# A decoder layer on one core: the weight split and the second half of the values move to the last step of an attention turn

## The chip, the cores and the metric

The kernel runs as one program on one core of a Trainium2 chip. The metric is the device time of the whole program in microseconds. The time before is the median of three runs.

## The reference

The reference is one pre-norm decoder layer on 2 sequences of 1024 tokens of width 256. What the change touches is its first part, causal self-attention with 16 heads of 64:

```python
q = jnp.einsum('bse,hed->bhsd', x, Wq) + bq[None, :, None, :]
k = jnp.einsum('bse,hed->bhsd', x, Wk) + bk[None, :, None, :]
v = jnp.einsum('bse,hed->bhsd', x, Wv) + bv[None, :, None, :]
scores = jnp.einsum('bhsd,bhtd->bhst', q, k) / jnp.sqrt(jnp.float32(DH))
scores = jnp.where(causal[None, None, :, :], scores, -jnp.inf)
attn = jax.nn.softmax(scores, axis=-1)
out = jnp.einsum('bhst,bhtd->bhsd', attn, v)
...
x = x + attention(layernorm(x)); x = x + cross_attention(...); x = x + mixture_of_experts(...)
```

Cross-attention against 154 context rows and a feed-forward part with one shared and eight routed experts follow. The change doesn't touch them.

## The kernel before, in words

Every float32 product is computed in split form: each operand is kept as a rounded high part and a remainder (low part), and TensorE adds up two or three products of the parts.

Self-attention is cut into 16 **turns**: for each of 8 pairs of heads (p = 0 to 7) one turn for batch b = 0 and then one for b = 1. The turns (1 to 6) are in a loop whose body is turn (p, 1) followed by turn (p+1, 0); the other turns are written out. A turn has 16 **steps** (s = 0 to 15). Step s treats head s % 2 of the pair and query tile s // 2 of 128 rows. Every engine walks through the same steps in the order written out in its own `turn` function; semaphores tie the engines together, and each engine's queue is strictly in order.

In step s of a turn:

- TensorE computes the scores two steps ahead (`scores`, L1503 and L1506, into `sc`); at steps 14 and 15 these are steps 0 and 1 of the next turn. It then does a unit of "weights times values" when one is due (`weigh_values`, L1522), turns the probabilities P of step s by transposes into the two PSUM banks `tp` (L1551), and does one slot of the next turn's projections (`project`, L1450, or the transposes of the values, L1480, into the bank `acc[1]`).
- VectorE takes the row maximum of the scores two steps ahead (`row_max`, L843), adds a finished output unit (`take_output`, L861), and writes the remainder of the turned P (`low_probabilities`, L852), which frees the `tp` bank for the next transposes. Behind that comes `value_parts` (L837 a cast, L838 a subtraction), which splits half of the next turn's values from `acc[1]`: the first half at step 10, the second at step 14.
- ScalarE copies a finished unit's other half (`lower_output`, L1236), writes the high part of the turned P (`high_probabilities`, L1229), takes the exponential of the step two ahead (`softmax`, L1221, with a read of its accumulator), and copies a projection out (`take_projection`, L1193).
- GpSimd splits q and k (`parts`), scales a finished turn at step 8 (`scale_turn`, L696), and does the low part of the weight split.

At steps 12 to 15 a turn has two transposed groups of up to four tiles a step, one for each `tp` bank. The last two output units of a turn (units 6 and 7) are done in steps 0 and 1 of the next turn (`UNIT_BEHIND`). TensorE starts unit 7 only when VectorE has added up unit 6 (`o_taken`), since both use `acc[0]`. On VectorE a turn begins with `invert_sums` (L867, a reciprocal) and the copy of the next three biases (L874, 128x3), ahead of the row maximum of step 2 and `take_output` of unit 6.

The **weight split** is done once for a pair, in the turns with b = 0 of p = 0 to 6: at `SPLIT_AT`, 13, ScalarE copies the 128x768 weights of the next pair to their high part (`weights_high`, L1179), and GpSimd subtracts (`weights_low`, L656). TensorE waits for the result (`w_lo_ready`) at the first projection slot of the following turn, in its step 1. The DMAs that load the weights are issued by SyncE at the start of the turn, behind the store of an earlier turn's output.

The order written out for VectorE in a turn, before:

```python
low_probabilities(it, s)
if next_turn and s in SLOT_OF:
    value_parts(it + 1, 1 - b, (SLOTS if behind else FIRST_SLOTS)[SLOT_OF[s]])
```

Of the kernel before, what the change touches and what calls it, by code (L numbers as in the profile page):

```python
# [63 lines left out]
def decoder_layer(nc, x, ctx, mask, wq, wk, wv, bq, bk, bv, wo, bo, w_out, b_out,  # L64
# [30 lines left out]
    with ExitStack() as stack:  # L95
# [232 lines left out]
        STEPS = 2 * TB  # L328
# [11 lines left out]
        SLOTS = [("q", 0, 0), ("q", 1, 1), ("k", 0, 2), ("k", 1, 3), ("v", 0, 4), ("turn", 0, 0), ("v", 1, 5), ("turn", 1, 1)]  # L340
        FIRST_SLOTS = [SLOTS[0], ("k", 0, 1), ("q", 1, 2), SLOTS[3]] + SLOTS[4:]
        UNITS, QK, HALVES = 6, 4, 2
        SLOT_OF = {s: i for i, s in enumerate((1, 2, 5, 6, 9, 10, 13, 14))}
        SPLIT_AT = 13
        SCALE_AT = 8
        PV_UNITS = TB
        PREP = NB + 2
# [257 lines left out]
        def _(pool):  # L605
# [48 lines left out]
            def weights_low(p):  # L654
                pool.wait_ge(w_hi_ready, p + 1)
                pool.tensor_tensor(w_pair_lo, w_pair, w_pair_hi.bitcast(F32), ALU.subtract).then_inc(w_lo_ready, 1)  # L656
                pool.wait_ge(w_lo_ready, p + 1)
                pool.sem_inc(parts_begun, 1)
# [33 lines left out]
            def scale_turn(t, b):  # L692

                pool.wait_ge(inv_in, t * 32 + 32)
                pool.wait_ge(o_taken, t * PV_UNITS + PV_UNITS + FREE)
                pool.tensor_tensor(o_turn[b], o_turn[b], inv_b[b], ALU.mult).then_inc(o_scaled, 1)  # L696
                pool.wait_ge(o_scaled, t + 1 + FREE_2)
                pool.sem_inc(parts_begun, 1)

            def turn(p, b, next_turn, next_pair, behind):  # L700
                it = p * NB + b
                for s in range(STEPS):
                    if next_turn and s in SLOT_OF:
                        parts(it + 1, 1 - b, (SLOTS if behind else FIRST_SLOTS)[SLOT_OF[s]])
                    if behind and s == SCALE_AT:
                        scale_turn(it - 1, 1 - b)
                    if s == SPLIT_AT and next_pair and b == 0:
                        weights_low(p + 1)
# [50 lines left out]
        def _(v):  # L759
# [39 lines left out]
            def stage1_tile(t):  # L799
                normalize(t + 2)  # L800
                v.wait_ge(xT_hi_ready, t + 1)
                low_part(t, stage1_bank(t)).then_inc(xT_ready, 1)
                if t == 1:
                    take_biases()
                if t == 4:
                    statistics(2)
                    statistics(3)
# [21 lines left out]
            def value_parts(t, b, slot):  # L829

                what, half, k = slot
                if what != "turn":
                    return
                v.wait_ge(v_turned, t * HALVES + k + 1)
                new = acc[1][:].rearrange("p (j h d) -> p j h d", j=4, h=2)
                at = v_parts[b][:, half * 4:half * 4 + 4, :].rearrange("p j (g d) -> p j g d", d=DH)
                step(v.tensor_copy(at[:, :, 0::3, :], new))  # L837
                v.tensor_tensor(at[:, :, 1:3, :], new, at[:, :, 0::3, :].bitcast(F32), ALU.subtract).then_inc(v_taken, 1)  # L838

            def row_max(it, s):  # L840
                n = (s // 2 + 1) * P
                v.wait_ge(scores_done, it * STEPS + s + 1)
                v.tensor_reduce(neg_max[:, s % 2:s % 2 + 1], sc[:, (s % 2) * 1024:(s % 2) * 1024 + n], AX.X, ALU.max,  # L843
                                negate=True).then_inc(max_done, 1)

            def low_probabilities(it, s):

                i, h = s // 2, s % 2
                for k, t0, m in chunks[s]:
                    v.wait_ge(hi_taken[k], it * FILLS + fills[s][k])  # L850
                    at = slice(i % 2 * P, (i % 2 + 1) * P)
                    v.tensor_tensor(probT_lo[h][:, t0:t0 + m, at], tp[k][:, 0:m * P].rearrange("p (a b) -> p a b", b=P),  # L852
                                    probT_hi[h][:, t0:t0 + m, at].bitcast(F32), ALU.subtract).then_inc(turned_taken[k], 1)

            def take_output(it, b, n):

                own, _ = unit_rows(n)
                v.wait_ge(o_low_done, it * PV_UNITS + n + 1)
                if n == 0:
                    v.wait_ge(o_stored, it * 16 - 16 + 16 * FREE_2)  # L860
                v.tensor_tensor(o_turn[b][own, n // 2 * 2 * P:(n // 2 + 1) * 2 * P], acc[0][own, 0:2 * P], o_low[own, :],  # L861
                                ALU.add).then_inc(o_taken, 1)

            def invert_sums(it, b):

                v.wait_ge(exp_done, it * STEPS + STEPS)
                v.reciprocal(row_inv[b], row_sum[b]).then_inc(inv_ready, 1)  # L867

            def turn(p, b, next_turn, next_pair, behind):
                it = p * NB + b  # L870
                if behind:
                    invert_sums(it - 1, 1 - b)
                if next_turn:
                    v.tensor_copy(bias_now[:].unsqueeze(2), bias_qkv[:, :, ds(p + b, 1)])  # L874
                for s in range(STEPS):
                    if s + 2 < STEPS:
                        row_max(it, s + 2)
                    elif next_turn:
                        row_max(it + 1, s + 2 - STEPS)
                    if behind and s in UNIT_BEHIND:  # L880
                        take_output(it - 1, 1 - b, UNIT_BEHIND[s])
                    if s in UNIT_OF:
                        take_output(it, b, UNIT_OF[s])
                    low_probabilities(it, s)
                    if next_turn and s in SLOT_OF:
                        value_parts(it + 1, 1 - b, (SLOTS if behind else FIRST_SLOTS)[SLOT_OF[s]])
                    if not next_turn and s in CONTEXT_AT:
                        context_low(0, CONTEXT_AT[s])
                    if not behind and s in TILE_OF:
                        stage1_tile(TILE_OF[s])  # L890
# [9 lines left out]
            def context_low(b, h):  # L900
                v.wait_ge(ctxT_copied, b + 1)
                v.wait_ge(ctx_hi_ready, b * UH + h + 1)
                v.scalar_tensor_tensor(ctx_lo[b][:, :, h, :], ctxT[:, b, :, :], in_head[:, h:h + 1],
                                       ctx_hi[b][:, :, h, :].bitcast(F32), ALU.mult, ALU.subtract).then_inc(ctx_ready, 1)
# [108 lines left out]
            def counted_tiles(first, end):  # L1013
                with v.Fori(first, end) as j:
                    step.loop(j, 2 * (1 + NQ + 4 + 4))
                    yield j
                step.end(end - first)
            attention(turn, counted_loop)
            invert_sums(TURNS - 1, 1)
            take_output(TURNS - 1, 1, UNIT_BEHIND[0])  # L1020
# [150 lines left out]
        def _(act):  # L1171
# [66 lines left out]
            def take_prepared(piece):  # L1238

                act.wait_ge(prep_turned, piece + 1)  # L1240
                if piece < NB:
                    turned_ctx = acc[1][:, 0:C * K2].rearrange("p (c k) -> p c k", c=C)
                    for r, of_half in enumerate(half_rows):
                        for rows in half_rows:
                            i = act.activation(ctxT[rows, piece, r::2, :], turned_ctx[of_half], ACT.Copy)
                elif piece == NB:
                    i = act.activation(w_outT[:].rearrange("p c d -> p (c d)"), acc[1][:], ACT.Copy)
                else:
                    i = act.activation(b1T[:], acc[1][:, 0:(NE + 1) * FJ], ACT.Copy)
                i.then_inc(ctxT_copied, 1)  # L1250
# [10 lines left out]
            def turn(p, b, next_turn, next_pair, behind):  # L1261
                it = p * NB + b
                for s in range(STEPS):
# [20 lines left out]
                    if not next_turn and s in PREP_AT:  # L1284
                        take_prepared(PREP_AT[s])
                    if s == SPLIT_AT and next_pair and b == 0:
                        act.wait_ge(proj_done, (it + 2) * UNITS)
# [495 lines left out]
```

## Time and profile before

| what | value |
|---|---|
| time, median of 3 runs (lowest to highest) | 1357.69 us (1356.84 to 1359.8) |
| time of the profiled execution | 1361.29 us |
| its span | 1359.6 us |
| TensorE busy in the span | 1269.5 us (93%) |
| VectorE busy | 1035.6 us (76%) |
| ScalarE busy | 852.3 us (63%) |
| GpSimd busy | 501.3 us (37%) |
| mean granted TensorE clock | 0.978 |

In the profile PE is a TensorE matmul, PEld its weight load, DVE is VectorE, ACT ScalarE, POOL GpSimd, SP SyncE. L852 is line 852 of the kernel before. A row of the timeline has the start in the span, the duration (both us), engine, line, operation, output and input with their sizes, the number of instructions that the row merges, and in brackets the idle time before it with what ended it. Instructions of an in-order engine overlap a little in the records: the next one starts up to 0.1 us ahead of the end of the one before. So a cost in a queue is best read from start to start. The self-attention turns lie between about 40 and 680 us.

### The profile page before, as it was taken

How to read it: one execution, taken by the hardware profiler on the slowest of the kernel's cores; microseconds unless marked ns; L12 is line 12 of the kernel's file. 1: busy time of each engine (PE TensorE's matmuls, PEld its weight loads, DVE VectorE, ACT ScalarE, POOL GpSimd, SP SyncE). 2: the span in 40 equal slices, each digit the busy share in tenths (PEclk: the TensorE clock that was granted, in tenths of full speed). 3: DMA queues.
4: the chain of work that ended last, by engine and by line, in shares of the span. 5: the costliest groups of instructions: out<-in, count | busy, mean ns of one | idle time of the engine just before them, and what ended most of it. 6: DMA issues, size and time to landing. Idle time of an engine off the chain costs nothing.

```text
span 1359.6 us, 28612 instructions
## 1 busy us (share of the span) xinstructions
PE 1269.5 (93%) x9118; PEld 1143.2 (84%) x9118; DVE 1035.6 (76%) x2124; ACT 852.3 (63%) x1950; POOL 501.3 (37%) x537
## 2 busy tenths in 40 slices
PE   5899999999999999999889999999698999999997
PEld 3688888888888888888768888888697999999997
DVE  7677787777778777777767777777666888888878
ACT  4577777777777777777744454444334666666651
POOL 4546677656667765665011000001270000000035
PEclk9899999999999999999999999999698999999999
DMA  6301010011101001100431111101426667666745
GB/s 184 112 16 44 17 43 24 23 43 31 43 15 43 27 20 43 32 30 19 129 114 44 44 44 47 44 25 43 143 101 209 223 224 218 213 218 217 229 133 148
DMA packets 120267, 122.99 MB, mean 90 GB/s; under 512 B 20482, under 2 KB 109078, under 8 KB 120086
## 3 DMA queue, kind: packets, MB, share of 16 engines
q1 hardware_dynamic: 116374, 111.81, 26.6%
q0 software_dynamic: 3840, 10.49, 2.4%
q8 instruction: 30, 0.49, 0.2%
q14 instruction: 23, 0.19, 0.0%
HBM read 93.31 MB, written 28.97 MB: 90 GB/s over the span
## 4 chain that ended last, share of the span: by engine, by line
PE 76%; DVE 8%; ACT 7%; issue 3%; POOL 3%; DMA 2%; DVEq 0%; ACTq 0%; SPq 0%; POOLq 0%
PE sc L1619 11%; PE acc L1726 11%; PE acc L1522 11%; PE acc L1450 9%; PE sc L1503 8%; PE tp L1551 8%; PE acc L1575 4%; PE acc L1699 3%; POOL x_sorted L747 2%; PE sc L1604 2%; ACT arena L1221 2%; PE tp L1679 2%; ACT arena_r L1229 2%; DVE arena_r L852 1%; PE sc L1607 1%
## 5 line engine op out<-in xcount | busy, mean ns | idle before, releaser
L843 DVE TENSOR_REDUCE arena<-sc 128x1 f32<-128x128 f32 (+7 forms) x256 | 191.8, 749 | 73.7 <-PE sc L1506 73.6
L852 DVE TENSOR_TENSOR arena_r<-tp,arena_r 128x512 fp32r<-128x512 f32 (+3 forms) x384 | 201.1, 551 | 42.0 <-ACT arena_r L1229 36.6
L1221 ACT ACTIVATE arena<-sc,arena 128x128 f32<-128x128 f32 (+7 forms) x256 | 190.3, 743 | 29.7 <-DVE arena L843 29.7
L1229 ACT ACTIVATE arena_r<-tp 128x512 fp32r<-128x512 f32 (+3 forms) x384 | 176.5, 492 | 38.3 <-PE tp L1551 32.2
L1503 PE MATMUL sc<-arena_r 128*128 128x512 f32 (+3 forms) x768 | 195.3, 363 | 3.7 <-ACT arena L1221 3.7
L1366 ACT ACTIVATE arena<-sc,b1T 128x256 f32<-128x256 f32 x248 | 104.0, 471 | 148.1 <-PE sc L1619 137.7
L1726 PE MATMUL acc<-arena_r 128*128 128x256 f32 x1488 | 188.5, 287 | 8.7 <-DVE arena_r L1048 8.7
L1726 PEld LDWEIGHTS acc<-arena_r 128*128 128x128 f32 x1488 | 183.4, 195 | 8.8 <-issue 8.8
L1522 PE MATMUL acc<-arena_r 128*128 128x256 f32 (+1 forms) x1280 | 177.5, 286 | 14.0 <-DVE arena_r L852 7.9
L1551 PE MATMUL tp<-ident,arena 128*128 128x128 f32 x1152 | 177.7, 280 | 11.4 <-DVE arena_r L852 11.4
L1522 PEld LDWEIGHTS acc<-arena_r 128*128 128x128 f32 x1280 | 162.4, 192 | 18.1 <-DVE arena_r L852 9.2
L687 POOL TENSOR_TENSOR arena_r<-wo_sb,arena_r 64x512 fp32r<-64x512 f32 x120 | 154.1, 1284 | 8.3
L1503 PEld LDWEIGHTS sc<-arena_r 128*128 128x128 f32 x768 | 133.9, 192 | 23.8 <-ACT arena L1221 4.5
L1551 PEld LDWEIGHTS tp<-ident,arena 128*128 128x128 f32 x1152 | 123.8, 142 | 19.0 <-DVE arena_r L852 16.1
L672 POOL CAST arena_r<-wo_sb 64x512 fp32r<-64x512 f32 x120 | 73.0, 608 | 180.3 <-ACT wo_sb L1193 163.6
L1619 PE MATMUL sc<-arena_r 128*128 128x256 f32 x1104 | 136.9, 284 | 0.0
L1619 PEld LDWEIGHTS sc<-arena_r 128*128 128x128 f32 x1104 | 134.8, 193 | 0.0
L754 POOL DMA_INDIRECT context<-y_sorted,dest x16 | 16.2, 1011 | 292.0 <-DMA y_sorted<-arena 287.4
L1450 PE MATMUL acc<-xT_hi,arena_r 128*128 128x512 f32 x384 | 116.6, 426 | 3.1 <-POOL arena_r L656 2.0
L1236 ACT ACTIVATE arena<-acc 64x256 f32<-64x256 f32 x128 | 48.4, 378 | 69.4 <-PE acc L1522 67.0
L1087 DVE TENSOR_TENSOR arena_r<-arena,arena_r 128x512 fp32r<-128x512 f32 x124 | 86.2, 696 | 4.3
L861 DVE TENSOR_TENSOR x_sb<-acc,arena 64x256 f32<-64x256 f32 x128 | 53.8, 421 | 44.3 <-ACT arena L1236 41.2
(200 smaller groups left out, 2334.4 us busy)
## 6 DMA issues: line engine op xcount, KB each, us to landing
arena<-in_L_ffn_exp_w_dram SPq DMA_DIRECT2D x23, 1024.0 KB, 5.6
arena<-in_L_ffn_exp_w_dram SPq DMA_DIRECT2D x46, 512.0 KB, 3.8
x_sb<-row_inverses SPq DMA_DIRECT2D x32, 256.0 KB, 3.8
attention_out<-x_sb SPq DMA_DIRECT2D x16, 512.0 KB, 2.7
arena<-attention_out SPq DMA_DIRECT2D x16, 512.0 KB, 4.0
x_sorted<-zero_rows SPq DMA_DIRECT2D x46, 128.0 KB, 1.9
arena<-x_sorted SPq DMA_DIRECT2D x23, 256.0 KB, 3.6
y_sorted<-arena SPq DMA_DIRECT2D x23, 256.0 KB, 5.5
```

Source lines behind the costliest of these rows:

```text
L687: i = pool.tensor_tensor(lo[h][other[h], at], new[own[h], :], hi[h][own[h], at].bitcast(F32), ALU.subtract)
L843: v.tensor_reduce(neg_max[:, s % 2:s % 2 + 1], sc[:, (s % 2) * 1024:(s % 2) * 1024 + n], AX.X, ALU.max, negate=True).then_inc(max_done, 1)
L852: v.tensor_tensor(probT_lo[h][:, t0:t0 + m, at], tp[k][:, 0:m * P].rearrange("p (a b) -> p a b", b=P), probT_hi[h][:, t0:t0 + m, at].bitca ...
L1221: act.activation(prob[s % 2][:, 0:n], sc[:, (s % 2) * 1024:(s % 2) * 1024 + n], ACT.Exp, bias=neg_max[:, s % 2:s % 2 + 1], accum_out=row_s ...
L1229: act.activation(probT_hi[h][:, t0:t0 + m, i % 2 * P:(i % 2 + 1) * P], tp[k][:, 0:m * P].rearrange("p (a b) -> p a b", b=P), ACT.Copy).the ...
L1366: y = act.activation(h_raw[k % 2][:, i, :], sc[:, k * 512 + i * BLK:k * 512 + (i + 1) * BLK], ACT.Gelu, bias=b1T[:, ds(first_bias + 2 * k ...
L1450: mm = pe.matmul(bank[:], w[:, kind, c, :], x[:, c, tokens], start=(i == 0), stop=(i == len(terms) - 1))
L1503: pe.matmul(sc[:, at + n0:at + n0 + w], q_parts[b][h][:, i * P:(i + 1) * P], k[b][h][:, n0:n0 + w], start=(r == 0), stop=(r == 1 and not l ...
L1522: mm = pe.matmul(acc[0][:, cols], v_parts[b][:, r, h * P:(h + 1) * P], part[h][:, r, cols], start=(r == 0 and part is probT_hi), stop=(r = ...
L1551: tr = pe.transpose(tp[k][:, r * P:(r + 1) * P], prob[h][:, (t0 + r) * P:(t0 + r + 1) * P], ident[:])
L1619: mm = pe.matmul(sc[:, k * BLK:(k + 1) * BLK], w[:, c, at], x(c), start=(i == 0), stop=(i == len(terms) - 1))
L1726: mm = pe.matmul(acc[tt][:, 0:D], h[:, k, rows], w[:, k, :], start=(k == 0 and i == 0), stop=(k == FJ - 1 and i == 2))
```

## The change

`SPLIT_AT` goes from 13 to 15, for ScalarE and GpSimd both. VectorE no longer takes the steps of its two `value_parts` from the list of slots, but from a table of its own: step 10 for the first half, as before, and step 15 in place of 14 for the second.

```diff
-        SPLIT_AT = 13
+        SPLIT_AT = STEPS - 1
+        VALUES_AT = {0: 10, 1: STEPS - 1}
...
                     low_probabilities(it, s)
-                    if next_turn and s in SLOT_OF:
-                        value_parts(it + 1, 1 - b, (SLOTS if behind else FIRST_SLOTS)[SLOT_OF[s]])
+                    for half in range(2):
+                        if next_turn and s == VALUES_AT[half]:
+                            value_parts(it + 1, 1 - b, ("turn", half, half))
```

## Rows read from the trace of the kernel before

**Rows 1.** The page: busy time of TensorE, and the chain that ended last by engine.
```profile
PE 1269.5 (93%) x9118; PEld 1143.2 (84%) x9118; DVE 1035.6 (76%) x2124; ACT 852.3 (63%) x1950; POOL 501.3 (37%) x537
...
PE 76%; DVE 8%; ACT 7%; issue 3%; POOL 3%; DMA 2%; DVEq 0%; ACTq 0%; SPq 0%; POOLq 0%
```

**Rows 2.** The timeline around the end of a turn without a weight split.
```profile
514.78 1.10 ACT L1229 ACTIVATE arena_r<-tp 128x512 fp32r<-128x512 f32 x2
...
515.43 1.29 DVE L852 TENSOR_TENSOR arena_r<-tp,arena_r 128x512 fp32r<-128x512 f32 x2 [0.91 <-ACT arena_r L1229]
...
516.18 1.26 PE L1551 MATMUL tp<-ident,arena 128*128 128x128 f32 x8 [0.31 <-DVE arena_r L852]
516.64 0.68 DVE L837 CAST arena_r<-acc 128x512 fp32r<-128x512 f32 x1
...
516.87 1.20 ACT L1229 ACTIVATE arena_r<-tp 128x512 fp32r<-128x512 f32 x2 [0.64 <-PE tp L1551]
...
517.96 0.28 DVE L843 TENSOR_REDUCE arena<-sc 128x1 f32<-128x128 f32 x1
518.16 1.28 DVE L852 TENSOR_TENSOR arena_r<-tp,arena_r 128x512 fp32r<-128x512 f32 x2
518.27 0.37 ACT L1221 ACTIVATE arena<-sc,arena 128x128 f32<-128x128 f32 x1 [0.20 <-DVE arena L843]
518.54 0.19 ACT L1221 ACTIVATION_READ_ACCUMULATOR arena<-sc,arena 128x1 f32 x1
519.36 0.24 DVE L867 RECIPROCAL arena<-arena 128x16 f32<-128x16 f32 x1
...
519.51 0.10 DVE L874 COPY bias_now<-bias_qkv 128x3 f32 x1
519.53 0.41 DVE L843 TENSOR_REDUCE arena<-sc 128x1 f32<-128x256 f32 x1
...
519.69 0.38 ACT L1236 ACTIVATE arena<-acc 64x256 f32<-64x256 f32 x1 [0.95 <-PE acc L1522]
...
520.10 0.42 DVE L861 TENSOR_TENSOR x_sb<-acc,arena 64x256 f32<-64x256 f32 x1 [0.16 <-ACT arena L1236]
```

**Rows 3.** The timeline around the end of a turn with a weight split.
```profile
553.96 0.86 ACT L1179 ACTIVATE arena_r<-wo_sb 128x768 fp32r<-128x768 f32 x1
...
554.70 1.10 ACT L1229 ACTIVATE arena_r<-tp 128x512 fp32r<-128x512 f32 x2
...
554.90 1.82 POOL L656 TENSOR_TENSOR arena_r<-wo_sb,arena_r 128x768 fp32r<-128x768 f32 x1 [1.80 <-ACT arena_r L1179]
...
560.01 0.42 DVE L861 TENSOR_TENSOR x_sb<-acc,arena 64x256 f32<-64x256 f32 x1 [0.15 <-ACT arena L1236]
...
560.48 2.11 PE L1522 MATMUL acc<-arena_r 128*128 128x256 f32 x16 [0.47 <-DVE x_sb L861]
...
562.48 1.17 PE L1450 MATMUL acc<-xT_hi,arena_r 128*128 128x512 f32 x4
```

**Rows 4.** VectorE and GpSimd in the timeline of the prelude.
```profile
11.39 0.35 POOL L645 IOTA route<- 128x128 f32 x1
11.40 0.37 DVE L781 COPY bias_now<-bias_qkv 128x3 f32<-128x3 f32 x1
...
13.05 1.80 POOL L656 TENSOR_TENSOR arena_r<-wo_sb,arena_r 128x768 fp32r<-128x768 f32 x1
13.08 1.92 DVE L796 TENSOR_SCALAR arena<-x_sb,mean_var,rstd 128x256 f32<-128x256 f32 x1
```

**Rows 5.** Two lines by themselves: count, then duration in ns (min/median/max).
```profile
L796 DVE TENSOR_SCALAR arena<-x_sb,mean_var,rstd x16: 393/411/1918, 8.1 to 45.6; 128x256 f32<-128x256 f32 x16
```
```profile
L874 DVE COPY bias_now<-bias_qkv x15: 101/102/155, 40.2 to 598.4; 128x3 f32 x12, 128x3 f32<-128x3 f32 x3
```

**Rows 6.** The timeline at the start of the last turn.
```profile
637.43 0.14 PEld L1419 LDWEIGHTS acc<-ident,arena 128*128 128x128 f32 x1
...
638.73 2.09 PE L1522 MATMUL acc<-arena_r 128*128 128x256 f32 x16
```

## The prediction

> **What bounds the kernel now.** I read the page first: TensorE is busy 93% of the span, and the chain that ended last runs through it for 76%, with 8% on VectorE and 7% on ScalarE [rows 1]. So inside a turn only what makes TensorE stand still counts. The chain in order of time then shows where that is: at the end of every turn it leaves TensorE twice. The timeline of one turn end without a split [rows 2] and one with it [rows 3] shows both places. There are 15 such turn ends with a next turn behind them, 7 of them with a split.
>
> *First gap.* ScalarE writes the high part of step 14 (L1229, 514.78), VectorE its remainder (L852, 515.43), and only that frees the first `tp` bank for step 15's transposes (L1551, 516.18) [rows 2]. Where there is a split, L1179 sits ahead of L1229 on ScalarE: 553.96 to 554.70 from start to start, 0.74 us [rows 3], and everything down this chain is 0.74 us later.
>
> *Second gap.* TensorE finishes unit 6, ScalarE copies half of it (L1236, 519.69), VectorE adds (L861, 520.10), and then unit 7 may start: L861 ends at 560.43 and TensorE, idle for 0.47 us, starts at 560.48 [rows 3]. VectorE stood idle for only 0.16 us ahead of L861, and from L852 at 515.43 until then it has no other pause: remainder 14, values, row maximum, remainder 15, reciprocal, copy, row maximum [rows 2]. So L861 has 0.16 us of slack against VectorE's own queue. Behind unit 7 TensorE's work follows almost without a pause, so a later L861 is a later turn.
>
> **The change part by part.** The two moves are nearly independent; a turn end has the one or both.
>
> *The split leaves step 13.* In the 7 turns with a split, L1229 of step 14 starts 0.74 us earlier [rows 3]. TensorE can use this: step 15's transposes waited for L852 only. Gain 0.74 x 7 = 5.2 us, if nothing else is later.
>
> *The values go from step 14 to step 15.* They cost VectorE 1.32 us of queue (L837 at 516.64 to L843 at 517.96) wherever they stand [rows 2]. Taken out of step 14, they leave room: the row maximum (0.20 us start to start, 517.96 to 518.16) comes at 516.64, and VectorE is free at 516.84. But remainder 15 can't start then: its high part starts on ScalarE at 516.87, since it waits for the transposes, and remainder 14 followed its high part by 0.65 us (514.78 to 515.43), so remainder 15 starts at 516.87 + 0.65 = 517.52. VectorE idles 0.68 us. In the old order the values filled exactly this hole; now they are paid behind it. Onwards: remainder 15 takes 1.20 us (518.16 to 519.36), so values at 518.72, reciprocal at 520.04, copy at 520.19, row maximum of step 2 at 520.21 (spacings of rows 2), and L861 behind it, at some 0.33 us (its 0.41 us less the usual 0.08 us of overlap): 520.55, in place of 520.10. Unit 7 is later by **0.45 us** at each turn end. What covered the values is gone, and nothing new hides them. The later `v_taken` itself costs nothing within the turns: the values are done at 520.04, and the projection that reuses the bank comes behind unit 7 (at 562.48 with a split [rows 3]).
>
> *The split arrives at step 15.* ScalarE had a hole of 0.95 us ahead of L1236 [rows 2]. There L1179 (0.86 us [rows 3]) goes. With the 0.74 us gained, the high part of step 15 starts near 556.05, the exponential L1221 some 1.1 us later (1.20 us less the overlap [rows 2]), and L1179 behind its accumulator read, which starts 0.27 us on [rows 2], near 557.5, to end near 558.4. L1236 is due near 558.85, so ScalarE pays nothing, with 0.4 us to spare. GpSimd's L656 followed L1179's end by 0.08 us and takes 1.82 us [rows 3]: now 558.45 to 560.25. TensorE wants `w_lo_ready` only behind unit 7, at 562.48 before, so that wait is still covered by over 2 us. Nothing is queued behind L656 on GpSimd until q is projected. The split issues no DMA, and the loads that wait for `w_lo_ready` on SyncE wait for the split of the pair before, a turn earlier. `inv_ready` is later by 0.7 us and is used in step 2, behind unit 7.
>
> *But L656 now runs beside the start of the turn on VectorE.* The bias copy L874 would come at about 520.19 - 514.78 + 553.96 = 559.4, in the middle of L656. The trace has this meeting in another place: L796, a VectorE instruction from SBUF to SBUF that takes 0.41 us, started 0.03 us behind GpSimd's L656 in the prelude and took 1.92 us, ending 0.15 us behind it [rows 4, 5]. The same three-column copy (L781) took 0.37 us when it started with a 0.35 us GpSimd instruction, and 0.10 us as L874, at turn starts, where GpSimd is idle [rows 4, 5]. In the old place L656 ran beside L852 and L837, which read PSUM and show no lengthening: L852 takes 1.29 us in a turn end with no L656 too [rows 2]. So I take the copy to wait until L656 ends. Then it ends near 560.25, give or take 0.15 us, the row maximum starts with that end, and L861 comes 0.33 us later, at 560.3 to 560.6, against 560.01 before [rows 3]. I take the middle: **0.45 us later** than before, in place of the 0.3 us earlier (0.45 - 0.74) of the two moves without this meeting.
>
> The Trainium skill (SBUF — State Buffer, Who interferes with whom) has a rule for it: GpSimd's only SBUF port pair is VectorE's second, a copy in a two-port mode takes it as an exclusive lock, and whoever started first holds it for the whole instruction. The 1.92 us of rows 4 agree with that. Read so, the rule makes the copy wait as I take it, and L837, which has its source in PSUM, not; without it the sum would be the second case below.
>
> *The last boundary* (into turn 15) differs. TensorE there does transposes into `acc[1]` (L1419 at 637.43) in step 0, and they wait for all values. This boundary's values are done at 636.66 + 1.40 = 638.06 by the same working, so L1419 starts near 638.12, 0.69 us later, and unit 7 behind it (638.73 [rows 6]) too.
>
> **Sum.** 7 turn ends with a split at +0.45, 7 without at +0.45, the last at +0.69: 6.3 + 0.7 = **+7.0 us**. The profiled execution took 1361.29 us for a span of 1359.6; 7.0 us are 0.51%. The runs' median is 1357.69, 3.6 us below the profiled one, and the turns repeat the same way in any run, so 1364.7.
>
> **Bounds.** With the copy's wait ending early or late, 7 x 0.3 to 7 x 0.6 in place of 7 x 0.45: +6.0 to +8.0. The 0.45 us of the values can be off by 0.1 us in 14 places: 1.4 us either way. With the runs' own spread this gives 1362 to 1367.5.
>
> **The rivals.**
>
> 1. *The three-column copy does not wait for L656.* For: L781 is a single case, against a GpSimd instruction that only writes, and an L796 at other times overlapped GpSimd work at its usual 0.41 us. Against: 1.92 us beside this very L656. Then a turn end with a split gains 0.29 us: 7 x -0.29 + 7 x 0.45 + 0.69 = +1.8 us, **1359.5**.
> 2. *Faster: remainder 15 starts as soon as VectorE is free.* If the high part of step 15 were ready at 516.84, VectorE would have no hole, the values would merely change places, and the move would cost 0. The splits then give 7 x -0.74 = -5.2 us, **1352.5**. It takes a copy that doesn't wait as well. This decides from the point where the values cost under 5.2 / 15 = 0.35 us a turn end. Against: the transposes of step 15 wait for remainder 14 in both orders [rows 2].
> 3. *Slower still: the split does not fit into ScalarE's hole, or L656 holds up more than the copy.* 0.4 us of spare time is little, and the loop's own instructions lie there. 0.3 us more at 7 ends: +9.1 us, **1366.8**.
> 4. *The change does nothing that counts*, because other waits have as much slack as I gave to L861: near **1357.7**. The 0.16 us of idle time speaks against it.
>
> **How the numbers follow.** My forecast 0.60, rival 1 0.17, rival 2 0.07, rival 3 0.11, rival 4 0.05. 0.2% are 2.7 us, about what a measurement of this kernel can tell from no change. Faster: rival 2 and a little of rivals 1 and 4, 0.09. Same: most of rivals 1 and 4, 0.17. Slower: the rest, 0.74. The predicted time is 1364.7. The likeliest case alone spans 1362 to 1367.5; to leave no more than 2 in 10 out the range goes down to rival 1: 1359 to 1367.5.
>
> **What would show it.** In the new timeline: L1229 of step 14 right behind L1193 in every turn, the step 14 gap on TensorE shorter by 0.7 us at splits; VectorE idle for about 0.7 us ahead of remainder 15; L837 behind it; L861 with no idle time ahead of it, and TensorE idle for 0.9 to 1.1 us ahead of unit 7 where it was 0.47 [rows 3]. At the 7 splits L874 takes some 0.8 us in place of 0.10, ending with L656. An L874 of 0.10 us beside L656 would make rival 1 right; an L852 of step 15 at 516.9 by this timeline, rival 2; an L1236 that starts behind L1179 with TensorE long done, rival 3.

## The result and the profile after

The changed kernel takes 1373.16 us (median of 4 runs, 1370.53 to 1375.16), against 1358.74 us (1356.84 to 1361.15) for the kernel before, whose three runs of the table above got a fourth: a ratio of 1.0104, 95% interval 1.0079 to 1.0129, or 14.4 us slower. The direction was forecast; the forecast size, 7.0 us, is half of what came. The profiled execution took 1372.95 us for a span of 1371.2 us. Below the edited lines its line numbers are one or two higher: L852 of before is L853, L861 L862, L867 L868, L874 L875, L1179 L1181, L1229 L1231, L656 L657, L1522 L1524, L1551 L1553, L1450 L1452.

The page of the changed kernel, in the rows that answer to [rows 1]:

```profile
PE 1274.4 (93%) x9118; PEld 1147.7 (84%) x9118; DVE 1042.2 (76%) x2124; ACT 852.7 (62%) x1950; POOL 500.8 (37%) x537
...
PE 73%; DVE 10%; ACT 7%; issue 4%; POOL 3%; DMA 2%; DVEq 0%; SPq 0%; ACTq 0%; POOLq 0%
```

TensorE does the same 9118 matmuls and is busy 4.9 us longer for them; VectorE is busy 6.6 us longer for the same 2124 instructions. Work got slower, not only later.

The timeline around the end of a turn without a split, to be read against [rows 2]:

```profile
524.39 1.10 ACT L1231 ACTIVATE arena_r<-tp 128x512 fp32r<-128x512 f32 x2
...
526.25 0.28 DVE L844 TENSOR_REDUCE arena<-sc 128x1 f32<-128x128 f32 x1
...
527.11 1.29 DVE L853 TENSOR_TENSOR arena_r<-tp,arena_r 128x512 fp32r<-128x512 f32 x2 [0.58 <-ACT arena_r L1231]
...
528.32 0.68 DVE L838 CAST arena_r<-acc 128x512 fp32r<-128x512 f32 x1
...
530.15 0.40 DVE L862 TENSOR_TENSOR x_sb<-acc,arena 64x256 f32<-64x256 f32 x1
...
530.79 2.08 PE L1524 MATMUL acc<-arena_r 128*128 128x256 f32 x16 [1.08 <-DVE arena_r L853]
```

VectorE idles 0.58 us ahead of remainder 15 (L853), the values (L838) stand behind it, and L862 has no idle time ahead of it any more. From L1231 to L862 it is 5.76 us, where [rows 2] have 5.32: 0.44 us later.

The same around the end of a turn with a split, against [rows 3]:

```profile
564.03 1.10 ACT L1231 ACTIVATE arena_r<-tp 128x512 fp32r<-128x512 f32 x2
...
567.55 0.84 ACT L1181 ACTIVATE arena_r<-wo_sb 128x768 fp32r<-128x768 f32 x1
...
568.47 1.82 POOL L657 TENSOR_TENSOR arena_r<-wo_sb,arena_r 128x768 fp32r<-128x768 f32 x1 [5.33 <-ACT arena_r L1181]
...
569.43 0.88 DVE L875 COPY bias_now<-bias_qkv 128x3 f32<-128x3 f32 x1
570.23 0.41 DVE L844 TENSOR_REDUCE arena<-sc 128x1 f32<-128x256 f32 x1
570.56 0.40 DVE L862 TENSOR_TENSOR x_sb<-acc,arena 64x256 f32<-64x256 f32 x1
...
571.02 3.12 PE L1524 MATMUL acc<-arena_r 128*128 128x256 f32 x16 [1.68 <-DVE x_sb L862]
...
574.02 1.68 PE L1452 MATMUL acc<-xT_hi,arena_r 128*128 128x512 f32 x4
```

The bias copy takes 0.88 us and ends at 570.31, with the GpSimd subtraction (570.29). TensorE pauses for 1.68 us. And then what the prediction had not: the 16 matmuls of unit 7 take 3.12 us where they took 2.11 [rows 3], and the next four 1.68 us where they took 1.17.

The windows of whole turns (from reciprocal to reciprocal) show why. The columns are the stretch, its length, busy time and instructions of PE, PEld, DVE, ACT and POOL, the granted TensorE clock as a share of 2.4 GHz, DMA share and GB/s. First the kernel before:

```profile
480.08:519.36 39.28, 38.14 (x264) 32.92 (x263) 29.41 (x56) 29.96 (x71) 25.08 (x25) 1.00 0.14 37
519.36:559.27 39.91, 38.04 (x263) 32.82 (x263) 29.39 (x56) 30.68 (x72) 26.93 (x26) 1.00 0.09 26
```

Then the changed kernel: a turn behind a split (the turn that follows it), one without, and another behind a split; and the 3 us that follow the pause in the last.

```profile
407.59:448.04 40.45, 38.20 (x263) 32.85 (x262) 30.18 (x55) 30.03 (x72) 26.12 (x26) 1.00 0.13 36
448.04:487.68 39.64, 38.07 (x262) 32.84 (x261) 29.41 (x55) 30.60 (x73) 25.91 (x26) 1.00 0.08 27
487.68:529.64 41.96, 39.73 (x263) 34.37 (x262) 30.19 (x55) 30.04 (x72) 26.12 (x26) 0.96 0.13 35
...
490.00:493.00 3.00, 3.00 (x17) 3.00 (x16) 0.00 (x0) 0.00 (x0) 0.00 (x0) 0.50 0.00 0
```

A pair of turns took 79.19 us before. After, it takes 80.09 us where the clock stays at 1.00, 0.90 us more: that is the 0.45 us a turn end of the sum. In the third row the clock falls to half (1.2 GHz) behind the pause, and the turn takes 41.96 us in place of 40.45: 1.5 us more for the same work. This happened at 5 of the 7 turn ends with a split and at none of the others. So 7 us of the sum and 5 x 1.5 = 7.5 us of the clock make up the 14.4 us. (From the first reciprocal to the last the profiles show the same: 594.42 us before, 608.77 after, 14.35 us more.)

The clock also falls once within the last turn, in most of the profiles here, that of the kernel before included: from 637.29 to 678.37 us its granted clock is 0.96. There TensorE is busy for only 35.18 of 41.08 us, and the fall costs nothing that shows: in the profile of experiment 8 the last turn has no fall and takes 41.09 us. What follows on falls leaves the last turn aside, and the first.

### The profile page after: what moved, and what is told of

It is laid out like the page before. It is cut to its first block, busy times and chain, and to the rows that moved or that the text cites. A ratio compares the mean times of both kernels' runs of the same rounds, so it can differ in the third digit from the quotient of the medians.

```text
span 1371.2 us, 28612 instructions
## 1 busy us (share of the span) xinstructions
PE 1274.4 (93%) x9118; PEld 1147.7 (84%) x9118; DVE 1042.2 (76%) x2124; ACT 852.7 (62%) x1950; POOL 500.8 (37%) x537
## 4 chain that ended last, share of the span: by engine, by line
PE 73%; DVE 10%; ACT 7%; issue 4%; POOL 3%; DMA 2%; DVEq 0%; SPq 0%; ACTq 0%; POOLq 0%
PE sc L1621 11%; PE acc L1728 11%; PE acc L1524 9%; PE acc L1452 8%; PE sc L1505 8%; PE tp L1553 7%; PE acc L1577 4%; PE acc L1701 3%; POOL x_sorted L748 2%; PE sc L1606 2%; ACT arena_r L1231 2%; DVE arena_r L853 2%; ACT arena L1223 2%; PE tp L1681 2%; PE acc L1697 1%
## 5 line engine op out<-in xcount | busy, mean ns | idle before, releaser
L853 DVE TENSOR_TENSOR arena_r<-tp,arena_r 128x512 fp32r<-128x512 f32 (+3 forms) x384 | 201.5, 552 | 44.9 <-ACT arena_r L1231 39.3
L1524 PE MATMUL acc<-arena_r 128*128 128x256 f32 (+1 forms) x1280 | 181.6, 290 | 24.6 <-DVE arena_r L853 17.1
L1231 ACT ACTIVATE arena_r<-tp 128x512 fp32r<-128x512 f32 (+3 forms) x384 | 176.5, 492 | 38.1 <-PE tp L1553 31.8
L1728 PEld LDWEIGHTS acc<-arena_r 128*128 128x128 f32 x1488 | 183.1, 195 | 8.8 <-issue 8.8
L1524 PEld LDWEIGHTS acc<-arena_r 128*128 128x128 f32 x1280 | 166.4, 196 | 28.7 <-DVE arena_r L853 18.4
L1553 PE MATMUL tp<-ident,arena 128*128 128x128 f32 x1152 | 177.5, 280 | 6.3 <-DVE arena_r L853 6.3
L1553 PEld LDWEIGHTS tp<-ident,arena 128*128 128x128 f32 x1152 | 123.6, 142 | 13.9 <-DVE arena_r L853 10.9
L1452 PE MATMUL acc<-xT_hi,arena_r 128*128 128x512 f32 x384 | 119.5, 435 | 2.7 <-POOL arena_r L657 2.0
L1238 ACT ACTIVATE arena<-acc 64x256 f32<-64x256 f32 x128 | 48.4, 378 | 74.1 <-PE acc L1524 71.7
L862 DVE TENSOR_TENSOR x_sb<-acc,arena 64x256 f32<-64x256 f32 x128 | 53.6, 419 | 45.2 <-ACT arena L1238 42.1
```

The source lines that it names most:

```text
L1231: act.activation(probT_hi[h][:, t0:t0 + m, i % 2 * P:(i % 2 + 1) * P], tp[k][:, 0:m * P].rearrange("p (a b) -> p a b", b=P), ACT.Copy).the ...
L1452: mm = pe.matmul(bank[:], w[:, kind, c, :], x[:, c, tokens], start=(i == 0), stop=(i == len(terms) - 1))
L1524: mm = pe.matmul(acc[0][:, cols], v_parts[b][:, r, h * P:(h + 1) * P], part[h][:, r, cols], start=(r == 0 and part is probT_hi), stop=(r = ...
L1553: tr = pe.transpose(tp[k][:, r * P:(r + 1) * P], prob[h][:, (t0 + r) * P:(t0 + r + 1) * P], ident[:])
L1728: mm = pe.matmul(acc[tt][:, 0:D], h[:, k, rows], w[:, k, :], start=(k == 0 and i == 0), stop=(k == FJ - 1 and i == 2))
```

## The experiments

All ratios are to the kernel before, run beside them on the same chip: 1360.01 us (median of 17) for experiments 1 to 4, 1358.10 us (median of 11) for 5 to 8.

**1. The values alone.** The change with

```diff
-        SPLIT_AT = STEPS - 1
+        SPLIT_AT = 13
```

> Theory (three terms: the values behind remainder 15 cost 0.45 us a turn end; the split beside the bias copy costs 0.5 us instead of gaining 0.74; a TensorE pause of about 1.7 us at a turn end lets its clock fall to half, 1.6 us each time): with the values moved alone, unit 7 is 0.45 us later at 14 turn ends and 0.7 us at the last, TensorE's pause ahead of it is about 1.1 us and the clock stays at 1.00. Time +7 us, ratio 1.005. Rival (the loss belongs to the values, and their late end holds the whole turn): +12 us or more here. Rival (the values are free): no change.

Measured: ratio 1.0034 (1.0022 to 1.0046), 4.6 us slower (3.0 to 6.3). Two turns of it, behind a split and not:

```profile
82.78:122.40 39.62, 38.05 (x262) 32.81 (x261) 29.40 (x56) 30.00 (x72) 25.20 (x25) 1.00 0.14 38
122.40:162.78 40.38, 38.08 (x262) 32.82 (x261) 29.41 (x56) 30.59 (x73) 27.00 (x26) 1.00 0.09 28
```

Each turn is 0.3 to 0.5 us longer than before, first to last reciprocal 600.48 us against 594.42, so +6.1 us there; the pause ahead of unit 7 is 0.9 to 1.1 us, and the clock falls at no turn end. Both rivals are out. The values cost a little less than was worked out: 6.1 us in the turns of this profile, and 4.6 us by the medians, whose interval ends at 6.3, below the 7 us expected.

**2. The split alone.** The change with

```diff
-        VALUES_AT = {0: 10, 1: STEPS - 1}
+        VALUES_AT = {0: 10, 1: 14}
```

> Theory: with the split moved alone the bias copy still meets GpSimd's subtraction and takes 0.8 us or more, TensorE's pause at the 7 turn ends with a split is about 1.7 us as in the changed kernel, and its clock falls at several of them. 7 x 0.5 = 3.5 us and some 5 x 1.6 = 8 us: +11 us, ratio 1.008. Rival (the copy's wait costs nothing that counts): -5 us, 0.996. Rival (the clock falls only where the values are late as well): +3.5 us, 1.0025.

Measured: 0.9964 (0.9950 to 0.9977), 4.9 us **faster**. The expectation of +11 us was wrong, and its mechanism with it; it hangs on 30 ns:

```profile
553.03 0.10 DVE L875 COPY bias_now<-bias_qkv 128x3 f32<-128x3 f32 x1
...
553.06 1.82 POOL L657 TENSOR_TENSOR arena_r<-wo_sb,arena_r 128x768 fp32r<-128x768 f32 x1 [5.65 <-ACT arena_r L1181]
...
554.09 2.11 PE L1524 MATMUL acc<-arena_r 128*128 128x256 f32 x16 [0.49 <-DVE x_sb L862]
```

The copy starts 0.03 us ahead of the subtraction and takes 0.10 us, TensorE's pause is no longer than before (0.49 us here), and no turn end has a fall. I had carried both times over from the full change. But with the values still at step 14, the row maximum of the next turn's step 1 waits behind them, and with it the exponential and ScalarE's part of the split: counted from the start of unit 6 the subtraction starts at 1.99 us (551.07 to 553.06) in place of 1.67 (566.80 to 568.47), and the copy at 1.96 us in place of 2.63. The two moves together bring about the meeting; neither does alone. Without it the split gives close to the 0.74 us x 7 = 5.2 us of the prediction's first part.

**3. Both moves, the bias copy out of the way.**

```diff
-                if next_turn:
+                if not behind:
                     v.tensor_copy(bias_now[:].unsqueeze(2), bias_qkv[:, :, ds(p + b, 1)])
...
                         row_max(it + 1, s + 2 - STEPS)
+                    if next_pair and s == STEPS - 1:
+                        v.tensor_copy(bias_now[:].unsqueeze(2), bias_qkv[:, :, ds(p + 1, 1)])
```

> Both moves, but the bias copy of the next turn is done in step 15, in the pause ahead of remainder 15 and ahead of GpSimd's subtraction. Theory: no meeting, so a turn end with a split gains 0.3 us in place of losing 0.5, TensorE's pause is about 1.0 us everywhere and the clock stays up: 7 x -0.3 + 7 x 0.45 + 0.7 = +1.8 us, ratio 1.001, against +14 us of the changed kernel. Rival (the clock falls for another reason): +8 to +10 us. Rival (another VectorE instruction waits for GpSimd in the copy's place): +7 us.

Measured: 1.0000 (0.9991 to 1.0009), where the sum had +1.8 us, a little beyond the interval. All 14 us are gone. The turns behind a split and the others are now alike,

```profile
82.11:121.68 39.57, 38.08 (x262) 32.83 (x261) 29.41 (x56) 29.96 (x72) 26.15 (x26) 1.00 0.14 38
121.68:161.24 39.56, 38.06 (x262) 32.81 (x261) 29.40 (x55) 30.56 (x73) 25.93 (x26) 1.00 0.09 28
```

79.13 us for the pair against 79.19: the splits give back what the values cost. TensorE's pause ahead of unit 7 is 0.8 to 1.0 us everywhere. No other VectorE instruction took the copy's place (the reciprocal takes 0.24 us, the subtraction 0.69, as before), though the reciprocal and the values' subtraction run beside GpSimd's there.

**4. The split and the early bias copy, without the values' move.** Edits of 2 and 3 together.

> The split at step 15, the values left at step 14, the bias copy in step 15. Theory: the 0.74 us of ScalarE's part of the split is gained at 7 turn ends and nothing is lost: -5.2 us, ratio 0.996. Rival (the pause that the split leaves is filled by something else, ScalarE's copy of unit 6 for one): no change.

Measured: 0.9966 (0.9953 to 0.9978), 4.7 us faster. The same as the split alone, as it should be; the copy starts 1.4 us ahead of the subtraction instead of 0.03 us. Of the two versions that beat the kernel before, this is the one that doesn't hang on 30 ns.

**5. Work in TensorE's pause.** The changed kernel with

```diff
+                    if b == 1 and next_turn and s == 1:
+                        for _ in range(6):
+                            pe.matmul(sc[:, 1536:2048], k_hi[b][0][:, 0:P], k_hi[b][0][:, 0:512], start=True, stop=True)
                     if behind and s in UNIT_BEHIND:
                         weigh_values(it - 1, 1 - b, UNIT_BEHIND[s])
```

> The changed kernel with six more 128x512 matmuls on TensorE (into a part of the scores' PSUM that nobody reads) in its pause ahead of unit 7, in the 7 turns behind a split. They are extra work, 1.4 us each time, that fits into the pause of 1.7 us. Theory (the pause lets TensorE's clock fall): no half-clock stretch at the turn ends any more, unit 7 takes 2.1 us everywhere, and the turns behind a split take 40.4 us in place of 41.9: some 7 to 8 us faster than the changed kernel, ratio to before 1.005. Rival (the slow unit 7 has another cause, such as VectorE or GpSimd beside it): as slow as the changed kernel, 1.010, or slower by the extra work.

Measured: 1.0054 (1.0041 to 1.0068), 6.9 us slower than before by the medians, while the changed kernel on the same chip had 1.0106. TensorE does 42 more matmuls and the kernel is 8 us faster for it. The timeline at one split (L1545 is the added work) and the window of the turn behind it, then the window over nearly all turns:

```profile
162.33 1.63 PE L1545 MATMUL sc<-arena_r 128*128 128x512 f32 x6
164.21 1.97 PE L1524 MATMUL acc<-arena_r 128*128 128x256 f32 x15 [0.24 <-DVE arena_r L853]
```
```profile
162.25:202.75 40.50, 39.78 (x270) 33.91 (x268) 30.22 (x56) 30.18 (x72) 26.18 (x26) 1.00 0.13 36
...
82.20:640.00 557.80, 541.41 (x3679) 464.45 (x3679) 415.01 (x754) 422.56 (x998) 363.71 (x357) 1.00 0.11 31
```

Unit 7 starts no earlier (4.22 us behind unit 6 here, as in the changed kernel), and the copy still waits (0.90 us). Only the pause is filled, and the clock stays up at all seven. What remains is the sum as predicted, 7 us.

**6. A pause without the split or the copy.** The order of before, with idle work on VectorE:

```diff
+                    if b == 1 and next_turn and s == 0:
+                        for i, n in enumerate((512, 512, 128)):
+                            v.tensor_reduce(hot1[:, i, 0:1], sc[:, 512:512 + n], AX.X, ALU.max, negate=True)
                     if behind and s in UNIT_BEHIND:
                         take_output(it - 1, 1 - b, UNIT_BEHIND[s])
```

> The order of the kernel before (split at 13, values at 14), with 1.4 us of idle VectorE work (row maxima of an unused part of the scores' PSUM) ahead of the addition of unit 6 in the 7 turns behind a split. No copy meets GpSimd. Unit 7 is 1.2 us later there and TensorE's pause about 1.8 us, as in the changed kernel. Theory: 7 x 1.2 = 8.4 us, and the clock falls at some of the 7 pauses for 1.5 us each: +13 to +19 us, ratio 1.010 to 1.014. Rival (the clock falls only when GpSimd's split runs there): +8.4 us, 1.006, clock 1.00 at all turn ends.

Measured: 1.0078 (1.0059 to 1.0098), with single runs from 1364.43 to 1374.02 us. In its profile the clock fell at 3 of the 7 pauses. Two of its turns, without and with a fall, their pauses 1.70 and 1.72 us:

```profile
244.61:284.93 40.32, 38.14 (x264) 32.93 (x264) 30.70 (x58) 29.96 (x71) 25.14 (x25) 1.00 0.13 36
324.86:366.71 41.85, 39.66 (x264) 34.33 (x264) 30.69 (x58) 29.97 (x71) 25.08 (x25) 0.96 0.13 35
```

So the fall needs neither GpSimd's subtraction nor the late values at the turn end; a pause made by other means brings it too, though not every time. The size was missed: 1.0078 lies below the 1.010 to 1.014 that I had said, and the interval ends at 1.0098. The 7 turns behind the added work are some 1.1 us longer in place of 1.2, and fewer pauses led to a fall than I had counted on; from the first reciprocal to the last the profile has 606.43 us, 12.0 more than before.

**7. The split alone, the copy one instruction later.** Experiment 2 with the bias copy queued behind the row maximum of step 2:

```diff
-                if next_turn:
-                    v.tensor_copy(bias_now[:].unsqueeze(2), bias_qkv[:, :, ds(p + b, 1)])
...
                         row_max(it + 1, s + 2 - STEPS)
+                    if next_turn and s == 0:
+                        v.tensor_copy(bias_now[:].unsqueeze(2), bias_qkv[:, :, ds(p + b, 1)])
```

> The split moved alone, as in the second run, where the bias copy started 0.03 us ahead of GpSimd's subtraction and took 0.10 us. Now the copy is queued one instruction later, behind the row maximum of step 2, so that it starts about 0.3 us into the subtraction. Theory (a copy that starts behind the subtraction waits for its end): the copy takes some 1.5 us in place of 0.10 at the 7 splits, unit 7 is 1.3 us later than with the split alone, the pause is about 2 us and the clock falls: 7 x 0.55 + 5 x 1.6 = +12 us against before, ratio 1.009, where the split alone gave 0.996. Rival (only the copy's place in the queue or the late values matter): as the split alone, 0.996.

Measured: 1.0059 (1.0046 to 1.0072), 8 us slower than before and 13 us slower than experiment 2, by the place of one three-column copy:

```profile
564.39 1.80 POOL L657 TENSOR_TENSOR arena_r<-wo_sb,arena_r 128x768 fp32r<-128x768 f32 x1 [5.67 <-ACT arena_r L1181]
...
564.63 1.59 DVE L880 COPY bias_now<-bias_qkv 128x3 f32<-128x3 f32 x1
...
566.13 0.41 DVE L862 TENSOR_TENSOR x_sb<-acc,arena 64x256 f32<-64x256 f32 x1
```

It started 0.24 us into the subtraction and ended 0.03 us behind it. The mechanism is as expected, the size is not: the expectation was +12 us (1.009), above the interval. The pauses are 1.64 to 1.84 us in place of 2, and the clock fell at 3 of the 7 in place of 5.

**8. The changed kernel again.**

> The changed kernel once more, beside these. Theory: the same turn ends with the copy at 0.88 us and a pause of 1.7 to 1.9 us at all 7 splits; the number of them at which the clock falls differs from the first profile's 5, and the time goes with it, 1.5 us each. Ratio 1.010. Rival (the falls are tied to particular turns): the same 5 places.

Measured: 1.0106 (1.0092 to 1.0121). The clock fell at 6 of 7 turn ends, among them the two that were spared in the first profile; the one spared now is

```profile
493.75 2.09 PE L1524 MATMUL acc<-arena_r 128*128 128x256 f32 x16 [1.79 <-DVE arena_r L853]
```

whose counterpart in the first profile is

```profile
489.61 3.48 PE L1524 MATMUL acc<-arena_r 128*128 128x256 f32 x16 [1.77 <-DVE arena_r L853]
```

The places are not fixed.

## Why the prediction was wrong

**The first gap and the split's gain** were right: experiments 2 and 4 gain 4.9 and 4.7 us, where 5.2 was the sum. A pair of turns takes about 78.5 us in experiment 2 in place of 79.2, so 0.7 us a split against the 0.74 of the sum.

**The values behind remainder 15** were right: 0.44 us later in the trace against 0.45, and 6.1 us over the turns of experiment 1. At the last boundary unit 7 starts 6.69 us behind the high part of step 14 (645.18 to 651.87) in place of 6.01 (632.72 to 638.73), 0.68 us later against 0.69. Over the whole program experiment 1 gives 4.6 us (3.0 to 6.3), less than these terms add up to.

**The split in ScalarE's hole** was right: L1181 ends at 568.39, and L1238 waited for TensorE, not for it.

**The bias copy beside GpSimd's subtraction** was right: 0.88 us in place of 0.10, L862 0.48 us later (6.53 us behind L1231 of step 14, where it had been 6.05 us behind L1179 [rows 3]), and experiments 3 and 7 show that the place of the copy alone makes the difference. (By the prediction's own terms, an end at 560.25 and 0.33 us more, the middle is 560.58 and not the 560.45 that the sum used; 0.48 us was measured, so this slip is not what failed.) The rule of the Trainium skill (SBUF — State Buffer, Who interferes with whom) that whoever starts first holds the pair is borne out for VectorE on both sides of it: 0.10 us with 0.03 us of lead, 1.59 us with 0.24 us of lag. GpSimd's subtraction takes 1.82 us behind so short a copy too, so no wait of GpSimd's shows. What I had not seen is that this meeting comes of both moves together. The prediction called them nearly independent; singly they give +4.6 and -4.9 us, together +14.4.

**The sum +7.0 us** is where it failed. The step that failed is its first term, 7 turn ends with a split at +0.45: that unit 7 is later by 0.45 us and that this is all such a turn end costs. The sum took TensorE's pause to cost only its own length, and unit 7 to run behind it as fast as before. But the split's gain moves unit 6 forward while the copy's wait moves unit 7 back, so the pause at the turn end of rows 3 grows from 0.47 us to 0.47 + 0.74 + 0.45 = 1.66 us; 1.68 was measured. At the other six splits it was 0.66 us before and is 1.67 to 1.86 us after. I never added these three up: the list of what would show it gives 0.9 to 1.1 us for every turn end, which is true only of those without a split. Behind a pause of that length the clock fell to half at 5 of 7 turn ends in one profile and at 6 of 7 in the other, for 1.5 us each, so that these turn ends cost about 2 us in place of 0.45. This is the missing half of the loss, shown by experiment 5, which fills the pause and is back at 7 us, and by experiment 6, which makes the pause by other means and has the falls.

The range ended at 1367.5 because its bounds held only the spread of the copy's wait and of the values' cost, and rival 3 only 0.3 us a turn end for what else might happen. No rival had the clock, although the page of before had a mean of 0.978, so the clock did fall somewhere in this program.

What stays open: why one pause of 1.7 us brings a fall and the next, as long, doesn't. Over the four profiles with such pauses (the changed kernel twice, experiments 6 and 7) the pauses are 1.62 to 1.86 us, and the clock fell at 17 of 28: those with a fall were 1.67 to 1.86 us long, those without 1.62 to 1.86. At the turn ends whose pause was at most 1.1 us it never fell.

## What to carry to other kernels

When one move takes work off ahead of the busiest engine and another lets it wait later, add both to the same pause, and ask what the pause does to that engine's clock: here a pause of 1.7 us cost another 1.5 us wherever the clock fell behind it. Two moves can meet that never do so singly: work out the times of both engines under the whole change and under each part, since a start 0.03 us ahead or 0.24 us behind decided over some 13 us. A tiny copy from SBUF to SBUF on VectorE belongs where GpSimd is idle, or ahead of GpSimd's work.

## What the runs showed of the hardware

- TensorE's granted clock fell from 1.00 to 0.50 (1.2 GHz) behind 17 of 28 pauses of 1.6 to 1.9 us between dense work, 1.5 us lost with each fall. The same kernel had 5 falls in one profile and 6 in another. The Trainium skill (TensorE: Matmul & The Clock Gate, Part 1: The HAM clock gate) says that the number of cold matmuls at the start of a kernel varies from run to run of the same kernel; the traces show such a variation in the middle of one too.
- A VectorE copy of three columns that starts 0.96 or 0.24 us into a 1.8 us GpSimd subtraction waits for the rest of it: it took 0.88 and 1.59 us and ended 0.02 and 0.03 us behind it. Started 0.03 us ahead of it, it took 0.10 us. A reciprocal of 16 columns from SBUF to SBUF, 0.8 us into the same subtraction, took its usual 0.24 us, and the values' subtraction with one input in PSUM its usual 0.69.
